# Softmax sums from ones between the value columns, and linear states by pairs of heads

**Profile.** One profiled execution on the slowest core, in us unless ns is written; L12 is line 12 of the kernel. 1 busy time (PEld: TensorE's weight loads), 2 busy tenths in 40 slices (PEclk: granted clock), 3 DMA queues, 4 the chain that ended last, 5 costly groups with the idle time before them and its releaser, 6 DMA issues. The chain is left out here.

```text
span 1858.6 us, 33929 instructions
## 1 busy us (share of the span) xinstructions
PE 1682.2 (91%) x12272; PEld 989.5 (53%) x12272; DVE 1492.0 (80%) x3952; ACT 850.1 (46%) x2043; POOL 364.3 (20%) x646
## 2 busy tenths in 40 slices
PE   4787887998999999998999989998999989997987
PEld 1354445554575556654575545654565545755634
DVE  6899787978888788978889688878889887786743
ACT  2643282437625365436625276344634366243231
POOL 2151013211122022120222021220221101320020
PEclk9799888998999999998999989999999989999998
DMA  9403305140322312150332202341321402300500
GB/s 198 62 24 61 42 5 79 20 51 13 47 48 35 46 35 34 29 68 13 48 47 36 35 25 36 48 54 28 47 36 33 50 13 36 48 2 0 81 2 12
DMA packets 76260, 75.67 MB, mean 41 GB/s; under 512 B 8575, under 2 KB 74543, under 8 KB 76079
## 3 DMA queue, kind: packets, MB, share of 16 engines
q1 hardware_dynamic: 63422, 60.92, 24.3%
q10 hardware_dynamic: 12672, 12.58, 2.2%
HBM read 17.77 MB, written 4.19 MB: 12 GB/s over the span
## 5 line engine op out<-in xcount | busy, mean ns | idle before, releaser
L863 PE MATMUL ps<-ST 111*128 111x256 bf16 (+7 forms) x1024 | 265.2, 319 | 55.5 <-ACT E L1248 35.3
L1248 ACT ACTIVATE E<-ps,NM 128x256 f32<-128x256 f32 (+3 forms) x512 | 258.7, 514 | 85.1 <-DVE NM L1561 57.8
L1554 DVE TENSOR_REDUCE BM<-ps 128x8 f32<-128x512 f32 (+2 forms) x384 | 228.0, 594 | 29.5 <-PE ps L864 27.2
L1605 DVE TENSOR_REDUCE TM<-ps 128x1 f32<-128x384 f32 (+3 forms) x384 | 210.3, 593 | 43.8 <-PE ps L864 43.1
L1280 ACT ACTIVATE E<-ps 128x1024 f32<-128x1024 f32 (+3 forms) x256 | 170.2, 702 | 143.3 <-PE ps L968 83.2
L1824 POOL TENSOR_SCALAR_AFFINE_SELECT E<-E 128x512 f32<-128x512 f32 x128 | 85.3, 666 | 765.4 <-ACT E L1266 765.4
L1834 POOL TENSOR_SCALAR_AFFINE_SELECT E<-E 128x256 f32<-128x256 f32 x256 | 126.1, 498 | 519.3 <-ACT E L1280 517.7
L864 PE MATMUL ps<-M,idb 128*128 128x128 bf16 x1024 | 209.5, 231 | 0.0
L863 PEld LDWEIGHTS ps<-ST 96*128 96x128 bf16 (+1 forms) x1024 | 104.4, 103 | 185.0 <-ACT E L1248 67.5
L1104 PE MATMUL ps<-WgT,hTB 128*128 128x352 f32 x512 | 164.5, 469 | 0.6 <-ACT hTB L1176 0.5
L1646 DVE RECIPROCAL rd<-ps 128x512 f32<-128x512 f32 x32 | 107.3, 3352 | 37.3 <-PE ps L983 20.8
(11 more groups left out here) (181 smaller groups left out, 3047.1 us busy)
## 6 DMA issues: line engine op xcount, KB each, us to landing
ST<-PT SPq DMA_DIRECT2D x384, 128.0 KB, 6.0
xn_keys<-in_x ACTq DMA_DIRECT2D x8, 512.0 KB, 3.9
xA<-in_x ACTq DMA_DIRECT2D x8, 512.0 KB, 3.8
out<-xC ACTq DMA_DIRECT2D x8, 512.0 KB, 2.9
ST<-MXT SPq DMA_DIRECT2D x192, 4.0 KB
w<-in_fc_q SPq DMA_DIRECT2D x2, 1024.0 KB
Wqkv<-in_wqkvT SPq DMA_DIRECT2D x2, 768.0 KB, 5.2
xB<-in_fc_s SPq DMA_DIRECT2D x2, 512.0 KB, 3.6
```

The costliest lines, as they stand in the source:

```text
L863: pe.matmul(d, ST[0:K, 0, p, c * P:(c + 1) * P], ST[0:K, 1, p, 0:w], start=True, stop=False)
L1248: ins = act.activation(E[:, i % 4, jj, 0:w], slot(now, key)[:, n * T // 2:n * T // 2 + w], ACT.Exp, bias=NM[:, i % 4, jj:jj + 1], accum_ou ...
L1554: return bm, counted(dve.tensor_reduce(bm, d.rearrange("p a (g n) -> p a g n", n=SEG), X, ALU.max))
L1605: dve.tensor_reduce(TM[:, c, positions], d, X, ALU.max, negate=True).then_inc(frees(now, key), 1)
```

**Timings so far.**

| | before |
|---|---|
| time, median of 3 (lowest to highest) | 1863.13 us (1860.07 to 1865.03) |
| profiled execution | 1860.58 us, span 1858.6 us |
| TensorE matmul busy | 1682.2 us (91%), 12272 instructions |
| VectorE busy | 1492.0 us (80%), 3952 instructions |
| ScalarE busy | 850.1 us (46%) |
| GpSimd busy | 364.3 us (20%) |
| mean granted TensorE clock | 0.956 |

**Computes.**

```python
# first attention, H = 16 heads, segments of 64 tokens (r = 8)
att_t = jax.nn.softmax(scores_t, axis=-1)          # own and previous segment, causal
out_t = jnp.einsum('bhnm,bmhd->bhnd', att_t, v)
...
w = w / (w.sum(axis=-1, keepdims=True) + NOISE_EPS)  # weight of each key for each segment
kv = jnp.einsum('bhrs,bshd,bshe->brhde', w, k, v)    # a 16x16 state per head and segment
out_lin = jnp.einsum('brlhd,brhde->bhrle', qc, kv)
y = tw * out_t + (1.0 - tw) * out_lin
return y @ Wc.T
...
# second attention
s = s + alibi[None] + mask
p = jax.nn.softmax(s, axis=-1)
o = jnp.einsum('bhqk,bhkd->bhqd', p, v).transpose(0, 2, 1, 3).reshape(B, T, E)
return o @ Wp.T
```

**Patch.** The value tile now holds a column of ones (set once) beside every value column, 66 columns for a pair of heads, of which quad 0 takes the first 32 and quad 1 the next 32, where ones and values have changed places. So one matmul in a column group gives weighted values and, on the rows between them, the sums of the exponentials; quad 0 goes to bank 6, quad 1 to bank 7, and the second matmul against the tile of ones is gone. ScalarE copies each bank to `QV`. SyncE gathers one row of sums per head (8 heads x 512 tokens) into a small 64x64 tile `ZC`, VectorE inverts that (and multiplies it with the mixing weights in attention 0), SyncE writes it to a scratch tensor in device memory, ScalarE's queue reads it back with each row spread over 16 partitions, and a VectorE product gives the output, once SyncE has also brought the values of both quads into one tile. The linear states are formed with weighted values in place of weighted keys, in four column groups of two heads each, several segments in one matmul; segment 0, whose state is zero, is left out. The scaled queries are staged and moved by eight transfers into an order by head. The planner's steps and its offsets are replaced to match.

```diff
+STATE_PIECES = ((0, 1, 3), (0, 4, 3), (0, 7, 1), (1, 3, 3), (1, 6, 2), (2, 5, 3), (3, 7, 1))
+LAST_PIECE = len(STATE_PIECES) - 1
...
-def v_plain(VP, c, half):
-
-    return VP[:, c, 4 * half:4 * half + 4, :].rearrange("p j (k e) -> p j k e", e=DH)[:, :, 0:4:3, :]
+def values_of(VP, chunks, heads):
+
+    return VP[:, chunks, heads, :].rearrange("p c j (s x) -> p (c j s) x", x=2 * DH + 1)[:, :, 0:2 * DH:2]
...
+                    def queries():
+                        for hh in range(2):
+                            yield ("qm", hh)
+                            sp.wait_ge(*qs_ready.at(now.next_element(), hh + 1))
+                            if 1 in now.turn.stages:
+                                sp.wait_ge(*group_filled(now, ("lin", hh)))
+                            for p in range(8):
+                                sp.dma_start(qTs[p * DH:(p + 1) * DH, hh, :], qs_stage(hh)[p:P:8, :]).then_inc(qs_moved[hh].sem, 16)
+
+                    def closing(L):
+                        for q in range(4):
+                            half, s = q // 2, q % 2
+                            yield ("zc", L, q)
+                            sp.wait_ge(*sums_copied[L].at(now, q + 1))
+                            if half == 1:
+                                sp.wait_ge(*inverse_out[L].at(now, 16))
+                            sp.dma_start(ZC[32 * s:32 * s + 32, :], QV[1 - s:P:32, s, :]).then_inc(divisors_in[L][s].sem, 16)
+                            if s == 0:
+                                continue
+                            sp.wait_ge(*divisors_in[L][0].at(now, 16 * (half + 1)))
+                            sp.dma_start(QV[1:P:2, 0, :], QV[1:P:2, 1, :]).then_inc(packed[L].sem, 16)
+                            yield ("zo", L, half)
+                            sp.wait_ge(*inverted[L].at(now, half + 1))
+                            sp.dma_start(z_rows[L, half].rearrange("s j (k n) -> (s j k) n", n=SEG), ZC[:, :]).then_inc(inverse_out[L].sem, 16)
...
-                    def state(half, r):
+                    def state(half, m):
 
                         key = ("kv", half)
-                        if r == 1:
+                        if m == 0:
                             start_group(key)
-                        d = slot(now, key).rearrange("p (r n) -> p r n", r=NSEG)
-                        n = half * 7 + r - 1
+                        n = half * len(STATE_PIECES) + m
+                        c, r, count = STATE_PIECES[m]
                         pe.wait_ge(*wk_ready.at(now, n + 1))
-                        chunks = (r + 1) // 2
-                        for c in range(chunks):
-                            mm = pe.matmul(d[:, r, :], WK[:, n % 2, c * P:(c + 1) * P], v_plain(VP, c, half),
-                                           start=(c == 0), stop=(c == chunks - 1))
-                        if r < NSEG - 1:
+                        weighted = WV[:, n % 2, 0:count * P].rearrange("p (r j s e) -> p r j e s", r=count, j=4, s=2)
+                        for j in range(4):
+                            mm = pe.matmul(slot(now, key)[32 * j:32 * j + 32, 32 * (r - 1):32 * (r - 1 + count)],
+                                           KTM[:, c, half * P + 32 * j:half * P + 32 * j + 32], weighted[:, :, j, :, :],
+                                           start=(m == 0), stop=(m == LAST_PIECE), skip_group_check=True)
+                        if m < LAST_PIECE:
                             mm.then_inc(kv_used.sem, 1)
                         else:
                             full(mm)
...
                     def linear_out(half):
                         key = ("lin", half)
                         start_group(key, [("kv", half)])
+                        pe.wait_ge(*qs_moved[half].at(now, 8 * 16))
                         d = slot(now, key)
-                        for r in range(NSEG):
-                            mm = pe.matmul(d[:, r * SEG:(r + 1) * SEG], KVB[:, r, :], qTs[:, half, r * SEG:(r + 1) * SEG],
+                        for r in range(1, NSEG):
+                            mm = pe.matmul(d[:, r * SEG:(r + 1) * SEG], KVB[:, r - 1, :], qTs[:, half, r * SEG:(r + 1) * SEG],
                                            start=True, stop=True)
                         full(mm)
...
-                        if i == 8:
-                            pe.wait_ge(*sums_read[0].at(now, 1))
+                        if c == 0 and half == 1:
+                            pe.wait_ge(*sums_copied[0].at(now, s + 1))
                         w = min(3 * SEG, T - c * P)
-                        for bank in (6, 7):
-                            for j in range(4):
-                                wt = VP[:, c, 4 * half + j, 32 * s:32 * s + 32] if bank == 6 else ONE[:, 32 * s:32 * s + 32]
-                                mm = pe.matmul(ps[32 * j:32 * j + 32, bank, c * P:c * P + w], wt, E0[:, i % E0_RING, j, 0:w],
-                                               start=(s == 0 and c == 0), stop=(s == 1 and c == NC - 1), skip_group_check=True)
+                        for j in range(4):
+                            mm = pe.matmul(ps[32 * j:32 * j + 32, 6 + s, c * P:c * P + w], VP[:, c, 4 * half + j, 32 * s:32 * s + 32],
+                                           E0[:, i % E0_RING, j, 0:w], start=(c == 0), stop=(c == NC - 1), skip_group_check=True)
                         mm.then_inc(pv_done[0].sem, 1)
...
-                        if n == 8:
-                            pe.wait_ge(*sums_read[1].at(now, 1))
+                        if c == 0 and half == 1:
+                            pe.wait_ge(*sums_copied[1].at(now, s + 1))
+                        elif c == 0 and 1 in now.turn.stages:
+                            pe.wait_ge(*sums_copied[0].at(now, s + 3))
                         w = T - c * P
-                        for bank in (6, 7):
-                            for j in range(4):
-                                wt = VP[:, c, 4 * half + j, 32 * s:32 * s + 32] if bank == 6 else ONE[:, 32 * s:32 * s + 32]
-                                mm = pe.matmul(ps[32 * j:32 * j + 32, bank, c * P:c * P + w], wt,
-                                               E1[:, (2 * n + j // 2) % 4, j % 2, 0:w],
-                                               start=(s == 0 and c == 0), stop=(s == 1 and c == NC - 1), skip_group_check=True)
+                        for j in range(4):
+                            mm = pe.matmul(ps[32 * j:32 * j + 32, 6 + s, c * P:c * P + w], VP[:, c, 4 * half + j, 32 * s:32 * s + 32],
+                                           E1[:, (2 * n + j // 2) % 4, j % 2, 0:w], start=(c == 0), stop=(c == NC - 1), skip_group_check=True)
                         mm.then_inc(pv_done[1].sem, 1)
...
+                    def closing(L):
+                        for q in range(4):
+                            half, s = q // 2, q % 2
+                            yield ("cp", L, q)
+                            act.wait_ge(*pv_done[L].at(now, 4 * (q + 1)))
+                            if (now.turn.number, q) == (0, 0):
+                                act.wait_ge(*group_filled(now, ("lo", 2)))
+                            if half == 1:
+                                act.wait_ge(*y_ready[L].at(now, 1))
+                            elif L == 1 and 1 in now.turn.stages:
+                                act.wait_ge(*y_ready[0].at(now, 2))
+                            act.activation(QV[:, s, :], ps[:, 6 + s, :], ACT.Copy).then_inc(sums_copied[L].sem, 1)
+                            if s == 1:
+                                yield ("rd", L, half)
+                                act.wait_ge(*inverse_out[L].at(now, 16 * (half + 1)))
+                                act.wait_ge(*divisors_in[L][1].at(now, 16 * (half + 1)))
+                                act.wait_ge(*packed[L].at(now, 16 * (half + 1)))
+                                for head in range(2):
+                                    act.dma_start(QV[head:P:2, 1, :], z_rows[L, half, head].unsqueeze(1).to_broadcast([4, DH, T]))                                        .then_inc(inverse_in[L].sem, 16)
+
                     def linear():
...
-                            act.activation(YT[:, half, :], slot(now, key)[:, 0:T], ACT.Copy).then_inc(frees(now, key), 1)
+                            act.activation(YT[:, half, 0:SEG], slot(now, key)[:, SEG:2 * SEG], ACT.Copy, scale=0.0)
+                            act.activation(YT[:, half, SEG:T], slot(now, key)[:, SEG:T], ACT.Copy).then_inc(frees(now, key), 1)
...
+                                if (L, hh) == (0, 1):
+                                    act.wait_ge(*qs_moved[x].at(element, 8 * 16))
...
                             yield ("C", L, half, 0)
-                            dve.wait_ge(*pv_done[L].at(now, 8 * (half + 1)))
-                            if half == 1:
-                                dve.wait_ge(*(y_ready if L == 0 else sums_read[1]).at(now, 1))
-                            elif L == 1 and 1 in now.turn.stages:
```

(120 more changed lines are left out.)

65 lines of the change are left out of this document (34 added, 31 removed), and 35 rows, old and new, of the table EARLIER.

**After the run.** New time over old: 1.0893, so slower.

The changed kernel takes 2028.97 us (2026.1 to 2033.07, 4 runs) against 1863.37 us: a ratio of 1.0893, 95% interval 1.0866 to 1.0919. It is slower by 166 us.

What follows compares the result with a forecast made beforehand. The prediction took TensorE to be the bound in the steady part, before and after the change. From 1863 us it took 190 us of TensorE work and added 20 us of new waits, giving 1693 us, range 1640 to 1770 us.

Steps and rivals of the forecast that it cites:

- 190 us of TensorE: TensorE's stream: ones matmuls (140 us), state matmuls (about 45 us) and one linear-output segment (some 4 us) leave, about 190 us.
- 20 us of new waits: Closings through several transfers, plus fill and drain: about 20 us of the gain expected to be lost.
- some 80 us on an engine that was busy under half of the time: ScalarE: takes 64 copies and 64 more DMA issues, some 80 us.
- this way to lose: 32 closings: three hops, 11.6 us against 3.35 us, ScalarE holding exponentials at read-back; 264 us added, near 1935 us; slower 0.05.
- the matmuls against the ones: TensorE's matmuls against the tile of ones: 157 us busy, gone without replacement, counted as 140 us because of overlapping tails.
- The state term: TensorE's linear-state matmuls: 76.2 us become 112 bundles at 0.25 us, 28 us in all, a gain of about 45 us.
- VectorE's relief: VectorE: the full-width reciprocal, 107.3 us, gives way to 32 small ones, bringing it down by about 95 us.

**Why the prediction was wrong.**

The forecast was 1693 us, the 1863 us less 190 us of TensorE plus 20 us of new waits, and faster with a chance of 0.93. The kernel takes 2029 us.

**The main cause is the new transfers, on whose completion engines with a fixed order wait.** Each closing of a half of the heads now gathers the sums, writes the inverses to device memory and reads them back, and each sequence moves its scaled queries by 16 transfers. With all of these left out and everything else kept, the changed kernel took 1802.6 us; with them it takes 2029 us. Without the closings' transfers alone it is 140 us faster, without the query moves alone 62 us.

**Most of that is queueing behind transfers that were there before.** SyncE brings query and key parts to the stack (the tile that TensorE forms the scores from) in bursts of twelve, and the issue of one burst holds its queue for 7.8 us. In the kernel before that cost little: TensorE waited 9.3 us for them in the whole run. Now the gather, the scratch write and the moves are issued on the same queue. With five of every six stack transfers left out and all new transfers kept, the kernel took 1861.9 us; the same cut in the kernel without new transfers moved it only from 1802.6 to 1786.6 us. So 151 of the 226 us arise only where new transfers and long bursts meet. In one closing the inverses waited 4.7 us until SyncE could issue the scratch write, and 6.8 us more until it had landed behind a burst; in the median a scratch write landed 1.7 us after its issue. The Trainium skill, "DMA: Bandwidth & Descriptors", section "Queues, rings and completion order", says that SP and ACT each own one row of rings and that descriptors are consumed in ring order. The landing times, 6.8 us behind a burst against 1.7 us, agree with that. Part of the remaining 75 us is likely the reverse, an old transfer behind new ones: TensorE waited 51.6 us for the rows of maxima that SyncE brings, in one case behind eight query moves and a scratch write; it still waited 45.2 us with five of six stack transfers left out, 18.3 us without the query moves, and not at all without any new transfer.

**New waits were put at 20 us; this step failed.** The 20 us stood without a working, and the new transfers cost 226 us. The forecast counted copies and issues as ScalarE's busy time ("some 80 us on an engine that was busy under half of the time") and took a half-idle engine for one that can wait. ScalarE's busy time rose by 33 us, but it runs its steps in an order fixed ahead: it stood 77.5 us for the query moves and 95.7 us (50.6 and 45.1) ahead of the steps behind the read-back, and it held what stands there, the exponentials that TensorE, GpSimd and VectorE need among it. TensorE's idle time went from 176.4 to 383.8 us.

**The forecast named this way to lose, but at 5% and undersized.** It priced three hops of a closing at 11.6 us and came to 1935 us if nothing else could run. From the second copy to the product a closing took 21.8 us on average, close to 36 us for the first of a full turn. The query moves were not in that sum at all.

**Moving the wait did not mend it, nor did a shorter closing.** With the read-back issued by SyncE, so that ScalarE no longer stood at it, the kernel took 2207 us, and VectorE's waits for the closing's transfers rose from 103.9 to 267.7 us, although a closing took only 13.9 us on average. Other orders were slower too: 2068 us with the old offsets of the plan (a closing at 13.8 us), 2139 us with the measured durations of the transfers in the plan. So the length of a closing does not decide; these runs point to what the engines hold back while they stand in their fixed order. Each of these runs also replanned the engines' orders; whether some order avoids the loss was not found out.

**The clock followed the gaps.** The mean granted clock fell from 0.956 to 0.895. The granted clock was 1.00, the upper of its two levels (1.2 and 2.4 GHz), ahead of a gap of 9.84 us in which TensorE stood, and 0.50, the lower one, for the 4.2 us behind it; the same matmul took 0.22 us ahead of the gap and 0.31 us behind it. Then the clock was 0.98 again, with TensorE busy throughout. The Trainium skill says in "TensorE: Matmul & The Clock Gate", section "What's actually happening", that activity releases the throttle; the trace agrees, with 0.50 and then 0.98 behind the gap. Without the new transfers the clock was 0.944. From there to the changed kernel TensorE's busy time rises from 1579.6 to 1645.2 us for the same 10576 matmul records, and its idle time by 165 us; together these are the whole difference.

**The 190 us of saved TensorE time were mis-sized.** Without any new transfer the change brings 57 us, and TensorE's busy time falls by 103 us. The term that failed is the matmuls against the ones, counted as 140 us from 157 us busy: with them alone left out, the kernel before came from 1864 to 1820 us, a gain of 44 us. TensorE's busy time fell by only 78 us (1682.2 to 1604.2), and 40 us of that came back as idle time. The busy time of a group holds what runs beside its neighbours; from start to start the ones had taken an estimated 115 us. The mean granted clock also fell, from 0.956 to 0.943. TensorE had 95% of a turn, but VectorE 83%, and the exponentials pass between the engines in a fixed order; relieving TensorE by 11 us in a turn shortened the turn by 6 us. Which chain then binds was not settled. The state term held roughly: 76.2 to 37.7 us busy, a bundle at 0.34 us where 0.25 us was put.

**What was right:** VectorE's relief. The reciprocals went from 107.3 to 17.2 us, a gain of 90 us against 95 us in the forecast. But the time did not follow VectorE's work.

**What to carry to other kernels.**

A half-idle engine with a fixed order is not free to wait: before a step is put on it that waits for a transfer, read what stands behind that step and who needs it. A transfer that others wait for costs the queue ahead of it, not only its own landing time, so look for the long bursts on the queue that it will share, and for old transfers that will now stand behind it. The length of the new chain is not the price: kernels with shorter closings were slower here. And the busy time of a group of matmuls was here far above what leaving it out brought (157 and 44 us); the time from start to start, an estimated 115 us, is nearer, but with a second engine at 83% of the same turn even that was too much.

**What the runs showed of the hardware that was not expected.**

Twelve transfers of 128 KB in a row held the issuing SyncE for 7.8 us, about 0.65 us each; eight query moves of 32 KB took 5.0 to 6.3 us to issue. A scratch write of 16 KB, once issued, still took up to 7.3 us to land, 1.7 us in the median. So transfers queued both ahead of their issue and behind it. And a group busy for 157 us, 8% of the span, was worth 44 us when it was left out alone.
